# Gates of the second attention multiplied behind the turn, with lanes on the partitions

### Which function is being tuned?

```python
W = (SHEP_EPS + dist) ** (-SHEP_P)
W = W / (SHEP_EPS + jnp.sum(W, axis=-1, keepdims=True))
A = jnp.einsum('bhqk,bhkd->bhqd', W, V)
...
Q, K, V, G = jnp.split(P, 4, axis=-1)          # P = Xn @ W_in.T + b_in, 16 heads of 8 lanes
O = (G * A).transpose(0, 2, 1, 3).reshape(b, t, d)
return X + jnp.einsum('btd,ed->bte', O, W_out) + b_out
```

### Which lines change?

The gates are made with lanes on the partitions and tokens along them (one product with the weights stationary, the bias a column), and are multiplied with the turned outputs as these leave PSUM, for both tiles by VectorE. The product with the gates in each group of heads, and ScalarE's copy, are gone. The row of biases is shorter by 128 numbers, the columns longer by one.

```diff
-ROWS = [("b_proj", D), ("b_router", TILES * E), ("b_vg", 2 * D), ("b_out", D)]
+ROWS = [("b_proj", D), ("b_router", TILES * E), ("b_v2", D), ("b_out", D)]
...
# ScalarE
-            act.wait_ge(s["oT_p"], 1)
-            nc.scalar.activation(oT[:, 0:P], oT_banks[0][:, 0:P], ACT.Copy).then_inc(s["oT_act"], 1)
...
# VectorE, values_and_gates
-                for t in range(TILES):
-                    last = nc.vector.tensor_tensor(gates[:, t, :], vg[:, t, D:2 * D], row["b_vg"][:, D:2 * D], ALU.add)
-                last.then_inc(s["gates"], 1)
+                nc.vector.tensor_scalar(gatesT[:], vg_bank[:, TILES * D:TILES * D + SEQ], col(B_G2), None, ALU.add
+                                        ).then_inc(s["gates"], 1)
...
# VectorE, divide
-                nc.vector.tensor_tensor(o0[:, g].rearrange("p t (h w) -> p t h w", w=DH), av[:, :, :, 0:DH],
-                                        spread(rden1[:, g], DH), ALU.mult).then_inc(s["o0"], 1)
-                dve.wait_ge(s["o0"], n + 1)
                 lanes = slice(g * PER_GROUP * DH, (g + 1) * PER_GROUP * DH)
-                nc.vector.tensor_tensor(o[:, :, lanes], o0[:, g], gates[:, :, lanes], ALU.mult).then_inc(s["o"], 1)
-
-            dve.wait_ge(s["gates"], 1)
+                nc.vector.tensor_tensor(o[:, :, lanes].rearrange("p t (h w) -> p t h w", w=DH), av[:, :, :, 0:DH],
+                                        spread(rden1[:, g], DH), ALU.mult).then_inc(s["o"], 1)
...
-            dve.wait_ge(s["oT_p"], 2)
-            nc.vector.tensor_copy(oT[:, P:SEQ], oT_banks[1][:, 0:P]).then_inc(s["oT"], 1)
+            dve.wait_ge(s["gates"], 1)
+            for t in range(TILES):
+                dve.wait_ge(s["oT_p"], t + 1)
+                tokens = slice(t * P, (t + 1) * P)
+                nc.vector.tensor_tensor(oT[:, tokens], oT_banks[t][:, 0:P], gatesT[:, tokens], ALU.mult).then_inc(s["oT"], 1)
...
# TensorE
             for t in range(TILES):
-                last = mm(vg_bank[:, t * 2 * D:(t + 1) * 2 * D], x2T[:, t, :], w_vg, start=True, stop=True)
+                mm(vg_bank[:, t * D:(t + 1) * D], x2T[:, t, :], w_vg[:, 0:D], start=True, stop=True)
+            last = mm(vg_bank[:, TILES * D:TILES * D + SEQ], w_vg[:, D:2 * D], x2T[:].rearrange("p t n -> p (t n)"), start=True, stop=True)
...
-            for t, done in enumerate(("oT_act", "oT")):
-                pe.wait_ge(s[done], 1)
+            for t in range(TILES):
+                pe.wait_ge(s["oT"], t + 1)
                 mm(r3[t], oT[:, t * P:(t + 1) * P], w_out, start=False, stop=True).then_inc(s["out_p"], 1)
```

More of the change, by code:

```diff
@@ L87 @@
 EPS, EPS_SQUARED = DEN + 1, DEN + 2
-B_Q2, B_K2 = DEN + 3, DEN + 4
-COLS = DEN + 5
-ROWS = [("b_proj", D), ("b_router", TILES * E), ("b_vg", 2 * D), ("b_out", D)]
+B_Q2, B_K2, B_G2 = DEN + 3, DEN + 4, DEN + 5
+COLS = DEN + 6
+ROWS = [("b_proj", D), ("b_router", TILES * E), ("b_v2", D), ("b_out", D)]
 def spread(ap, n):
@@ L109, in build @@
             lanes_low norms_p norms_high norms slots_p vg_p values gates slots_act slots_dve d_p u u_act dist logd
-            w inverse w_pool w_dve avT_p avT avT_act av_p rden1 o0 o oT_p oT oT_act out_p xb0 xb1 stats4 centred4 std4 rstd4 x3 x3_act
+            w inverse w_pool w_dve avT_p avT avT_act av_p rden1 o oT_p oT out_p xb0 xb1 stats4 centred4 std4 rstd4 x3 x3_act
             x3T_p x_high x_low x3T x3T_act logits1_p logits1 chain1 shifted1 exp1 picked1 cw w_high_act w_high_pool w_low
@@ L147, in build @@
         lanes_high, lanes_low = sb("lanes_high", [P, 2, SEQ], F32R), sb("lanes_low", [P, 2, SEQ], F32R)
-        values, gates = sb("values", [P, TILES, HEADS, SLOT]), sb("gates", [P, TILES, D])
+        values, gatesT = sb("values", [P, TILES, HEADS, SLOT]), sb("gatesT", [P, SEQ])
         avT = sb("avT", [P, GROUPS, SEQ])
         rden1 = sb("rden1", [P, GROUPS, TILES, PER_GROUP])
-        o0, o = sb("o0", [P, GROUPS, TILES, PER_GROUP * DH]), sb("o", [P, TILES, D])
+        o = sb("o", [P, TILES, D])
         oT, xb0, xb1 = sb("oT", [P, SEQ]), sb("xb0", [P, TILES, D]), sb("xb1", [P, TILES, D])
@@ L685, in values_and_gates @@
                 dve.wait_ge(s["set"], 6)
-                vg = vg_bank[:].rearrange("p (t n) -> p t n", t=TILES)
+                v2 = vg_bank[:, 0:TILES * D].rearrange("p (t n) -> p t n", t=TILES)
                 for t in range(TILES):
-                    last = nc.vector.tensor_tensor(values[:, t, :, 0:DH], vg[:, t, 0:D].rearrange("p (h w) -> p h w", w=DH),
-                                                   row["b_vg"][:, 0:D].rearrange("p (h w) -> p h w", w=DH), ALU.add)
+                    last = nc.vector.tensor_tensor(values[:, t, :, 0:DH], v2[:, t, :].rearrange("p (h w) -> p h w", w=DH),
+                                                   row["b_v2"].rearrange("p (h w) -> p h w", w=DH), ALU.add)
                 last.then_inc(s["values"], 1)
-                for t in range(TILES):
-                    last = nc.vector.tensor_tensor(gates[:, t, :], vg[:, t, D:2 * D], row["b_vg"][:, D:2 * D], ALU.add)
-                last.then_inc(s["gates"], 1)
+                nc.vector.tensor_scalar(gatesT[:], vg_bank[:, TILES * D:TILES * D + SEQ], col(B_G2), None, ALU.add
+                                        ).then_inc(s["gates"], 1)
             dve.wait_ge(s["w_pool"], 3)
@@ L1143, in layouts @@
     cols = np.concatenate([np.stack([f("L0_attn_ln_g"), f("L0_attn_ln_b"), b_qkv[2], f("L0_attn_b_gate"), b_qkv[0], b_qkv[1]], 1)]
-                          + [a.reshape(P, -1) for a in (den, np.full(P, LN_EPS, np.float32), np.full(P, LN_EPS * LN_EPS, np.float32), *b_qk.reshape(2, D))], 1)
+                          + [a.reshape(P, -1) for a in (den, np.full(P, LN_EPS, np.float32), np.full(P, LN_EPS * LN_EPS, np.float32), *b_qk.reshape(2, D), b_in[:, 3])], 1)
     rows = [f("L0_attn_b_proj"), np.concatenate([f("L0_ffn_router_b")] * TILES),
-            b_in[:, 2].reshape(D), b_in[:, 3].reshape(D), f("L1_attn_b_out")]
+            b_in[:, 2].reshape(D), f("L1_attn_b_out")]
     w_qk, w_vg = (w_in[:, part].transpose(3, 1, 0, 2).reshape(D, 2 * D) for part in (slice(0, 2), slice(2, 4)))
```

### What did one profiled run look like?

How to read it: one execution, slowest core, us unless ns; L and a number is a source line. 1 busy time by engine, 2 the same in 40 slices (tenths; PEclk the granted TensorE clock), 3 DMA queues, 4 the chain that set the end, 5 groups by cost and what they waited for, 6 DMA issues and landing times.

```text
span 88.2 us, 1704 instructions; the slowest of 8 cores (87.7 to 88.2 us)
## 1 busy us (share of the span) xinstructions
PE 77.8 (88%) x613; PEld 62.0 (70%) x613; DVE 61.8 (70%) x184; ACT 54.4 (62%) x93; POOL 42.7 (48%) x53
## 2 busy tenths in 40 slices
PE   4999999999799878993899888899999999999910
PEld 3658897568557546782665446499999999999900
DVE  2384675897766999995994775678676466376790
ACT  5156576777563999999999973663333323333630
POOL 6500304060089989999908970048499980000000
PEclk9999999999999955599999999999999999999999
DMA  1789999999700000000000000000000000000002
GB/s 25 175 217 295 254 374 318 348 347 370 277 32 0 0 0 7 0 0 0 0 0 0 0 7 0 0 0 4 0 7 0 0 0 4 0 0 7 0 0 60
DMA packets 2247, 6.89 MB, mean 78 GB/s; under 512 B 381, under 2 KB 1021, under 8 KB 2110
## 3 DMA queue, kind: packets, MB, share of 16 engines
q1 hardware_dynamic: 2094, 6.71, 24.3%
q10 hardware_dynamic: 144, 0.07, 0.3%
HBM read 6.65 MB, written 0.13 MB: 77 GB/s over the span
## 4 chain that ended last, share of the span: by engine, by line
PE 61%; ACT 27%; DVE 7%; issue 2%; DVEq 0%; ACTq 0%
PE bank L1098 11%; PE bank L806 9%; ACT sb_w L470 8%; ACT sb_w L487 7%; PE bank L1051 6%; PE bank L1052 6%; PE bank L1050 6%; ACT sb_w L492 5%; PE bank L880 4%; PE bank L809 2%; PE bank L898 2%; ACT L495 1%; PE bank L946 1%; DVE sb_stats L536 1%; PE bank L828 1%
## 5 line engine op out<-in xcount | busy, mean ns | idle before, releaser
L806 PE MATMUL bank<-sb_idle_high 128*128 128x256 bf16 x137 | 21.2, 307 | 3.2 <-ACT sb_w L487 1.7
L806 PEld LDWEIGHTS bank<-sb_idle_high 128*128 128x128 bf16 x137 | 14.7, 110 | 7.6 <-ACT sb_w L487 2.3
L522 ACT ACTIVATE sb_silu<-bank 128x256 f32<-128x256 f32 x22 | 8.4, 384 | 16.1 <-PE bank L1052 15.7
L371 POOL TENSOR_TENSOR sb_gu_low<-sb_gu_raw,sb_gu_high 128x512 fp32r<-128x512 f32 x11 | 14.1, 1281 | 0.8
L1050 PE MATMUL bank<-sb_x_high,sb_gu_high 128*128 128x256 f32 x42 | 13.3, 317 | 0.0
L1098 PE MATMUL bank<-sb_down_raw,sb_h 128*128 128x128 f32 (+1 forms) x88 | 13.2, 274 | 0.0
L780 DVE TENSOR_TENSOR sb_h<-bank,sb_silu 128x256 f32<-128x256 f32 (+2 forms) x23 | 9.3, 408 | 5.2 <-ACT sb_silu L522 5.1
L1052 PE MATMUL bank<-sb_x_high,sb_gu_low 128*128 128x256 f32 x42 | 11.7, 279 | 0.0
L1051 PE MATMUL bank<-sb_x_low,sb_gu_high 128*128 128x256 f32 x42 | 11.7, 279 | 0.0
L1098 PEld LDWEIGHTS bank<-sb_down_raw,sb_h 128*128 128x128 f32 (+1 forms) x88 | 11.6, 190 | 0.0
L369 POOL CAST sb_gu_high<-sb_gu_raw 128x512 fp32r<-128x512 f32 x10 | 6.2, 615 | 3.8 <-DVE sb_w L703 2.4
(11 more groups left out here) (218 smaller groups left out, 152.7 us busy)
## 6 DMA issues: line engine op xcount, KB each, us to landing
sb_gu_raw<-w_gu SPq DMA_DIRECT2D x3, 768.0 KB, 11.4
sb_down_raw<-w_down SPq DMA_DIRECT2D x1, 1536.0 KB, 18.5
sb_w_exp<-w_exp SPq DMA_DIRECT2D x1, 512.0 KB, 6.9
sb_gu_raw<-w_gu SPq DMA_DIRECT2D x1, 512.0 KB, 14.8
sb_front<-front SPq DMA_DIRECT2D x1, 384.0 KB, 8.3
sb_rows<-rows SPq DMA_DIRECT2D x1, 264.0 KB, 5.1
sb_sel_norms_raw<-sel_norms SPq DMA_DIRECT2D x1, 260.0 KB
sb_sel_lanes_raw<-sel_lanes SPq DMA_DIRECT2D x1, 256.0 KB, 7.8
```

The source lines that it names most:

```text
L371: pool.tensor_tensor(gu_low[:, lanes], gu_raw[:, lanes], gu_high[:, lanes].bitcast(F32), ALU.subtract).then_inc(s["w_low"], 1)
L522: nc.scalar.activation(silu[u % RING][:], gu_banks[u % 4][:, 0:SEQ], ACT.Silu).then_inc(s["silu"], 1)
L806: mm(bank[at][:, 0:SEQ], idle_high[:, 0:P], idle_high[:], start=True, stop=True)
```

### What were the times without the change?

| what | before |
|---|---|
| time, median of 3 runs | 89.83 us (89.7 to 90.21) |
| the profiled execution's own time | 89.89 us |
| its span, slowest core | 88.2 us |
| spans of all cores | 87.7 to 88.2 us |
| TensorE busy | 77.8 us (88%), filler included |
| VectorE busy | 61.8 us (70%) |
| ScalarE busy | 54.4 us (62%) |
| GpSimd busy | 42.7 us (48%) |
| chain that ended last | TensorE 61%, ScalarE 27%, VectorE 7% |

### What was expected?

The prediction took the VectorE and TensorE chain at the last group of heads to bound the stage: 0.26 us gained less about 0.05 given back, 0.2 us off 89.83, so 89.6 us, range 89.2 to 89.95.

### Did it help?

The kernel needs nearly the same time, 0.27% less.

The changed kernel takes 89.72 us (median of 20 runs, 89.39 to 89.95), the kernel before 89.85 us (median of 20 runs, 89.7 to 90.21). The ratio is 0.9973, with a 95% interval of 0.9962 to 0.9984: 0.24 us saved, between 0.14 and 0.34. The means of the same runs, 89.69 and 89.93 us, are 0.24 us apart as well, but the two medians only 0.13 us, so the second digit of the saving isn't settled by the runs.

A forecast was written before the change was run, and what follows sets the result against it.

The forecast's parts named there:

- The gain: Last group of heads: dropping the third VectorE step, the product with the gates, starts the turns 0.26 us earlier (52.96 less 52.70).
- The earlier groups' products: Gate products in the three earlier groups also go; counted for nothing, as they ran while ScalarE was still making weights.
- The making of the gates: At 40 us, the gates' additions fall from two to one while ScalarE's powers set the pace: counted for nothing.
- The give-back: After the turns, VectorE multiplies both tiles instead of sharing the copies with ScalarE: 0.03 to 0.08 us comes back.
- tile 0 about 0.03 late: Turned tile 0, multiplied by VectorE where ScalarE copied it, loses about 0.03 us.
- tile 1's statistics up to 0.04 late: Tile 1's output product would end near 54.70 to 54.76 (54.64 before), while its statistics begin at 54.72.
- The pair of multiplications: VectorE's two products on the turned tiles, sized 0.42 us together from two PSUM-and-SBUF additions, ending near 54.05 to 54.12.
- The way to a slower kernel that was feared most: Turned-tile products near 0.4 us apiece, in sequence; second statistics 0.4 us late, 90.0 us; no chance of its own given.
- The sum: Whole kernel: 0.26 less about 0.05, so 0.2 us off 89.83, or 0.2%: 89.6 us.

### Why was the prediction nearly right, and where it was off?

The change multiplies the outputs by the gates behind the turn to lanes by tokens, where they leave PSUM anyway, and no longer in each group of heads. The main cause of the measured 0.24 us (0.14 to 0.34) is the one VectorE step, the product with the gates in the last group of heads, that no longer stands between the last quotient and the turn. From the last reciprocals to the turn it was 0.78 us before and is 0.52 to 0.53 after, on all eight cores. With that one step put back in the changed kernel alone, the ratio to the kernel before was 1.0009 (0.9994 to 1.0024): the gain was gone.

- The gain was forecast as one step of 0.26 us, read as the distance from the quotient's start to the product's. It measured 0.26 us; with the products left out of the kernel before and both copies as they were, the way from the last reciprocals to the statistics fell from 2.00 to 1.75 us.
- The earlier groups' products were counted for nothing. Put back alone they left the stage at 1.83 us, as in the changed kernel. The third of them was 0.88 to 0.91 us long in the kernel before and ended only 0.02 to 0.05 us before the last reciprocals started; the forecast didn't look at that margin. On the slowest core (timeline: start us, us busy):

```profile
51.52 0.90 DVE L718 TENSOR_TENSOR sb_o<-sb_o,sb_gates 128x64 f32<-128x64 f32 x1
...
52.46 0.21 DVE L712 RECIPROCAL sb_rden<-bank 128x8 f32<-128x8 f32 x1
```

- The making of the gates was counted for nothing. The way from the squares to the copy of the last group's result is 26.91 us in both kernels. The shorter load of the bias rows, which the forecast didn't mention, lies ahead of these distances. The changed kernel with the last step put back had it too and came out at a ratio of 1.0009, where its distances alone, 0.09 us longer, give 1.0010; within that run's interval of 0.14 us either way the load is worth nothing.
- The give-back is the term that was mis-sized. It was put at 0.03 to 0.08 us, about 0.05: tile 0 about 0.03 late, because VectorE multiplies where ScalarE copied, and tile 1's statistics up to 0.04 late, because the two multiplications run one behind the other. It measured 0.09 us, and all of it on tile 0: from the turn to the output product 0.69 us before, 0.78 after. Tile 1 cost nothing: the output products keep their 0.71 us busy and the two statistics their 0.52. The forecast's 0.04 for tile 1 also had the second of the two statistics start at half of the pair's 0.52 us; it starts 0.22 us after the first. Of the 0.09, 0.02 is VectorE in place of ScalarE (both plain copies by VectorE: 0.71 us), and 0.07 is the wait for the gates that the change puts directly before the wait for the turn: the program gets a separate waiting instruction of 0.02 us, and the multiplication starts 0.045 us behind it. With only that wait moved up the instruction is gone and the way took 0.71 us. The forecast read durations of operations and passed over the waits in front of them.
- The pair of multiplications was taken to last 0.42 us, by two additions that read PSUM and SBUF. It lasted 0.49, and two plain copies did as well, so the second operand costs nothing here. A nearer row was in the same trace: the two additions that made the gates took 0.48 us.

```profile
40.44 0.48 DVE L692 TENSOR_TENSOR sb_gates<-bank,sb_rows 128x128 f32<-128x128 f32 x2
```

- The way to a slower kernel that was feared most, 0.4 us for each multiplication with the two one behind the other, didn't come: they took 0.29 and 0.28 us and started 0.21 us apart, so tile 1 was ready in time.
- The sum was 0.26 less 0.05, 0.2 us off, and 89.6 us; measured were 89.72. The traces give 0.17 us; the runs give 0.24 by their ratio, with an interval that holds both, and 0.13 by their medians. So the traces' 0.17 lies within what the runs allow, and the forecast's 0.2 can't be told from either. The cores' own starts of this stage differ by more than that in one execution (51.65 to 52.40 us), ahead of the stage that the change shortens.

On the wait, the Trainium skill (Perfetto Trace Analysis, Identifying Dependency Chains) says that an instruction waiting on several engines may have separate instructions for the additional wait conditions inserted ahead of it. The trace agrees: with both waits in front of the multiplication such an instruction stands on VectorE on all eight cores, and with one wait moved up there is none (0.78 and 0.71 us from the turn to the output product). Here the semaphores waited for are TensorE's and VectorE's own.

### What carries over to other kernels?

Count the steps between the last arrival and the next engine's start: a product that stands there can be moved behind the next transfer out of PSUM, where here the multiplication took the time of a copy (two in 0.49 us both ways). When it brings an input that was ready long before, wait for that input earlier, at a place where the engine is ahead anyway, and leave one wait in front of the operation that is on the chain. A saving of this size (0.17 us) is read from distances within a core, because the cores' starts spread over several times as much.

### What did the runs show of the hardware?

- A wait on a semaphore that was reached some 12 us before cost VectorE 0.07 us, standing in front of an operation together with the wait that really ended last: a separate waiting instruction of 0.02 us, and 0.045 us from its end to the operation.
- On VectorE two operations of 128x128 out of PSUM, one behind the other, took 0.49 us, as copies and as multiplications by a tile in SBUF. Two additions of a tile in SBUF took 0.48 us, and another two 0.42.
- A VectorE product of 128x64 with both inputs in SBUF took 0.22 us mostly, but 0.87 to 0.91 us where it began while a GpSimd product of 1.27 us was running, and ended 0.08 us after it (52.59, and 51.24 plus 1.27). In the kernel before, the second group's product began 0.13 to 0.17 us before the end of such a GpSimd product, took 0.22 to 0.25 us and ended 0.08 to 0.10 us after it. The quotients that read one input from PSUM kept 0.22 to 0.23 us, also while GpSimd ran. The Trainium skill (SBUF — State Buffer, SBUF: two separate sides) calls the port pair that VectorE and GpSimd share an exclusive lock, held for the whole instruction, which VectorE needs when it has two SBUF inputs, against a GpSimd operation that reads SBUF. The traces agree, with the numbers above.
